# Three streams of local layers instead of two, with the shorter stream memory and a new merge order

**Trace summary.** One profiled execution on the slowest core, in us unless ns is written; L12 is line 12 of the kernel. 1 busy time (PEld: TensorE's weight loads), 2 busy tenths in 40 slices (PEclk: granted clock), 3 DMA queues, 4 the chain that ended last, 5 costly groups with the idle time before them and its releaser, 6 DMA issues.

```text
span 1258.6 us, 23985 instructions
## 1 busy us (share of the span) xinstructions
PE 1020.1 (81%) x8124; PEld 521.6 (41%) x8124; DVE 950.0 (75%) x1945; ACT 919.7 (73%) x2782; POOL 507.8 (40%) x578
## 2 busy tenths in 40 slices
PE   2677877896887888878687988897898887889897
PEld 2232233332532343334235535544654553464473
DVE  3789887888679878977786588577668769857855
ACT  1799879887977798798757757755766765785684
POOL 5112162225312531432067256335726725643750
PEclk8699989998998899999989998998999899899999
DMA  6542214041130231310001101101101100110110
GB/s 203 166 132 67 67 34 123 9 127 39 35 93 17 76 89 35 92 38 2 9 0 36 27 1 31 31 9 38 31 2 30 30 11 9 30 31 1 30 32 17
DMA packets 28008, 59.17 MB, mean 47 GB/s; under 512 B 6192, under 2 KB 6384, under 8 KB 26736
## 3 DMA queue, kind: packets, MB, share of 16 engines
q1 hardware_dynamic: 27120, 56.33, 16.1%
q10 hardware_dynamic: 768, 1.31, 0.3%
HBM read 23.98 MB, written 18.87 MB: 34 GB/s over the span
## 4 chain that ended last, share of the span: by engine, by line
PE 31%; DVE 22%; ACT 11%; POOL 5%; issue 4%; ACTq 0%; DVEq 0%; POOLq 0%
PE psum L508 6%; PE psum L564 4%; PE psum L554 4%; DVE neg_max L1169 4%; PE psum L583 3%; ACT rot_work L978 3%; ACT E L885 3%; DVE rot_work L1236 3%; PE psum L543 3%; DVE work L1232 3%; DVE ss L1240 2%; POOL work L813 2%; PE psum L533 2%; PE psum L459 2%; PE psum L589 2%
## 5 line engine op out<-in xcount | busy, mean ns | idle before, releaser
L885 ACT ACTIVATE E<-psum,neg_max 128x512 f32<-128x512 f32 x512 | 349.0, 722 | 70.3 <-DVE neg_max L1169 52.4
L1169 DVE TENSOR_REDUCE neg_max<-psum 128x2 f32<-128x1024 f32 x256 | 308.2, 1215 | 54.8 <-PE psum L450 53.1
L805 POOL TENSOR_TENSOR work<-work,rot_work 128x512 f32<-128x512 f32 x128 | 162.6, 1271 | 182.4 <-DVE rot_work L1236 182.3
L978 ACT ACTIVATE rot_work<-psum,neg 128x128 f32<-128x128 f32 x512 | 185.7, 417 | 33.0 <-DVE neg L1258 23.5
L450 PE MATMUL psum<-v_rows,k_rows 64*128 64x512 f32 x512 | 129.0, 509 | 93.8 <-ACT E L885 64.6
L508 PE MATMUL psum<-wqkv_sb,hs 128*128 128x512 f32 x384 | 193.2, 644 | 8.9 <-DVE hs L1226 5.1
L818 POOL TENSOR_TENSOR rot_work<-rot_work,rz 128x512 f32<-128x512 f32 x128 | 132.8, 1043 | 166.7 <-DVE rz L1263 166.5
L783 POOL TENSOR_TENSOR qz<-qT,rz 128x32 f32<-128x32 f32 x128 | 30.9, 241 | 311.0 <-DVE rz L1173 306.5
L459 PE MATMUL psum<-E,qz 128*32 128x512 f32 x1024 | 147.9, 652 | 2.5 <-POOL qz L783 2.5
L450 PEld LDWEIGHTS psum<-v_rows,k_rows 64*128 64x128 f32 x512 | 52.0, 194 | 227.4 <-issue 101.0
L813 POOL TENSOR_TENSOR work<-work,rn 128x512 f32<-128x512 f32 x128 | 133.0, 1051 | 27.5 <-DVE rn L1128 27.3
(11 more groups left out here) (122 smaller groups left out, 1670.6 us busy)
## 6 DMA issues: line engine op xcount, KB each, us to landing
k_rows<-k_scr SPq DMA_DIRECT2D x128, 64.0 KB, 1.9
work<-v_al SPq DMA_DIRECT2D x16, 512.0 KB, 4.4
v_rows<-v_scr SPq DMA_DIRECT2D x124, 64.0 KB, 1.9
work<-v_al SPq DMA_DIRECT2D x16, 384.0 KB, 6.0
k_scr<-hi SPq DMA_DIRECT2D x16, 256.0 KB, 3.0
k_scr<-lo SPq DMA_DIRECT2D x16, 256.0 KB, 3.4
v_scr<-hi SPq DMA_DIRECT2D x14, 256.0 KB, 2.9
v_scr<-lo SPq DMA_DIRECT2D x14, 256.0 KB, 3.4
```

Source lines behind the costliest of these rows:

```text
L805: pool.tensor_tensor(qk[s][:, i, w, :], qk[s][:, i, w, :], sinp[s][:, n % 2, :], ALU.add).then_inc(rot_sum[s], 1)
L885: act.activation(E[:, (b * NG + g) % E_RING, 2 * half + m, :], pair[:, m], ACT.Exp, bias=neg_max[:, n, m:m + 1], accum_out=z[:, n, m:m + 1 ...
L978: last = act.activation(pr[s][:, u % PR_SLOTS, w, :], bank[:, 2 * W * w:2 * W * (w + 1)], ACT.Exp, bias=neg2[s][:, u, w:w + 1], accum_out= ...
L1169: dve.tensor_reduce(neg_max[:, n, :], pair, AX.X, ALU.max, negate=True).then_inc(max_ready, 1)
```

**Old kernel.**

| what | value |
|---|---|
| time, median of three runs | 1259.12 us |
| the profiled execution: its own time | 1260.61 us |
| its span in the trace | 1258.6 us |
| PE (TensorE matmul) busy | 1020.1 us, 81% |
| DVE (VectorE) busy | 950.0 us, 75% |
| ACT (ScalarE) busy | 919.7 us, 73% |
| POOL (GpSimd) busy | 507.8 us, 40% |
| mean busy share of the DMA queues q1 and q10 | 16.1% and 0.3% |

**Task.**

```python
x = L0_attn_x                                   # (8, 512, 128), f32
sa, ca, ga, sb, cb, gb = modulation(silu(L0_c) @ L0_wmod)
h = layernorm(x) * (1 + ca) + sa
q, k, v = (h @ W + b).reshape(b, 16, 8, 512)    # three projections
attn = softmax(einsum('bhdt,bhds->bhts', k, v) * temperature)
x = x + ga * einsum('bhdt,bhts->bhds', q, attn).reshape(b, 512, 128)
h = layernorm(x) * (1 + cb) + sb
for l in range(2):
    q, k, v = split(shift_token(h) @ wqkv[l])           # 8 heads of 64
    q, k = rotary_xpos(l2norm(q) * qs[l], l2norm(k) * ksc[l])
    h = h + local_attention(q, k, v) @ wo[l]            # each window of 64 sees itself and the one before
    a, g = split((layernorm(shift_token(h)) * lg[l] + lb[l]) @ w1[l] + b1[l])
    h = h + (a * gelu(g)) @ w2[l] + b2[l]
x = x + gb * h
```

**Change tried.** The streams become three: `x` takes batches 0, 1, 2, 5, `y` takes 3, 6 and `z` takes 4, 7. Both `y` and `z` begin in the place of the global attention; `z` also keeps its `y` and `hs` in the place of the inputs of batches 0 and 1, and so waits until `x` has finished these two. To make room, each stream holds half as large a `work` tile: two of the four query tiles lie in the buffer of transposed probabilities and the two others take the slots of key tiles 0 and 1, so that their rotary waits until those key tiles have been transposed; the heads' outputs are written over the transposed queries; and the feed-forward products lie in the buffer of the values. The gates of the global attention and its weights move into the memory that is released with it. The order strings and the bank string are new. Counting their letters up to the last `a`:

| engine | pieces of x beside a, before | after | pieces of local layers after a, before | after |
|---|---|---|---|---|
| PE | 188 | 127 | x 282, y 282 | x 249, y 188, z 188 |
| DVE | 176 | 120 | x 259, y 261 | x 228, y 174, z 174 |
| ACT | 176 | 119 | x 264, y 264 | x 233, y 176, z 176 |

A batch of local layers is 94 pieces on PE, 87 on DVE and 88 on ACT. On PE, 112 pieces of x and y stand between the last `a` and the first `z`.

```diff
-STREAMS = 2
-BATCHES = [[0, 1, 2, 4, 6], [3, 5, 7]]
+STREAMS = 3
+BATCHES = [[0, 1, 2, 5], [3, 6], [4, 7]]
+
+GIVEN = 2
...
 def merge(streams, order):
     for c in order:
-        next(streams["axy".index(c)])
+        next(streams["axyz".index(c)])
...
-            r["y"], r["hs"] = one("y", [D, T]), one("hs", [D, T])
+            if s == STREAMS - 1:
+                r["y"], r["hs"] = (x_sb[:, b].rearrange("p j f -> p (j f)") for b in BATCHES[0][:GIVEN])
+            else:
+                r["y"], r["hs"] = one("y", [D, T]), one("hs", [D, T])
             r["rot_work"] = one("rot_work", [P, 4, INNER])
-            r["work"] = one("work", [P, 2 * J * INNER])
+            r["work"] = one("work", [P, J * INNER])
...
-        y_tensors = stream_tensors(ctx, 1)
+        later_tensors = [stream_tensors(ctx, s) for s in range(1, STREAMS)]
...
-        qk = [w[:, :].rearrange("p (i w n) -> p i w n", i=J, w=2) for w in work]
-        v_sh = [w[:, J * INNER:].rearrange("p (i n) -> p i n", i=J) for w in work]
-        oT = [w[:, 0:PAIRS * T].rearrange("p (c t) -> p c t", c=PAIRS) for w in work]
+        v_sh = [w[:, :].rearrange("p (i n) -> p i n", i=J) for w in work]
...
-        up = [[w[:, (4 + n) * T:(5 + n) * T] for n in range(3)] for w in work]
+        up = [[v[:, n, :] for n in range(3)] for v in v_al]
...
+        oT = qT2
...
+        def qk_of(s, i, w):
+
+            if w == 0 and i < PT_SLOTS:
+                return prT[s][:, i].rearrange("p w n -> p (w n)")
+            i = i if w else i - PT_SLOTS
+            return work[s][:, INNER * i:INNER * (i + 1)]
+
...
         def enter_wait(eng, s, k):
             if s and k == 0:
                 a_over(eng)
+                if s == STREAMS - 1:
+                    eng.wait_ge(out_ready[0], GIVEN)
...
                         for i in range(J):
+                            if i >= PT_SLOTS:
+                                b_heads(s, k, l, i - PT_SLOTS, 1)
+                                yield
                             b_project(s, k, l, i, 0)
                             yield
-                        for w in (1, 0):
-                            for i in range(J):
-                                b_heads(s, k, l, i, w)
-                                yield
+                        for i in range(J - PT_SLOTS, J):
+                            b_heads(s, k, l, i, 1)
+                            yield
+                        for i in range(J):
+                            b_heads(s, k, l, i, 0)
+                            yield
...
                 dve.wait_ge(sq_ready[s], (k * L + l) * 2 * J + n + 1)
+                if w == 0 and i >= PT_SLOTS:
+                    b_see(dve, s, k, ("kT", l, i - PT_SLOTS))
+                elif w == 0 and l == 0:
+                    passed(dve, stored[s], 16 * k)
                 bank, free = b_see(dve, s, k, ("qk"[w], l, i))
...
-            merge([a_stream(), b_stream(0), b_stream(1)], ORDER["DVE"])
+            merge([a_stream(), b_stream(0), b_stream(1), b_stream(2)], ORDER["DVE"])
```

More of the change, by code:

```diff
@@ L69 @@
         "aaaaaaaaaaaaaaaaaaaaaaaaaaaaaaaaaaaaaaaaaaaaaaaaaaaaaaaaaaaaaaaaaaaaaaaaaaaaaaxaaaaaaaaaaaaaaaaaaaaa"
[L70 to L78, removed]
@@ L79 @@
-        "yyyyyyyxyyyxyyxxxyyxxxxyxxyxyyxxyxyxyyxyyyxyyyyxyxxxxyyxxxyyyxxyxyxxyxxxxxxxyyyyyyyxxyxyyyyyyyyxyyxx"
-        "xxyyxyxyyxxxxyxyxxyyyxyxxyyxyyyyyyxxyyyxxyyyxyyxxxxxyxxxyxyyyyyyyy"
+        "aaaaaaaaaaxaaxxxxxxaxaaxxaaaaaaaxxaaaaxxxxaaaaaaaaaaaaaaaxxxxaaaaaaaaaaaaaaaaaaaaaaaaaaaaaaaaaaaaaaa"
+        "aaaaaaaaaaaaaaaaaaaaaaaaaaaaxxaaaxaaxaaaaaaaaaaaaaaaaaaaaaaaaaaaaaxxxaxaxxaaaxxaaaxaaaaxxaaaaaaxaaax"
+        "aaaaaaxaaaaxaxaxaaaxxxxxaaaaaaxaaaaaxxaaxxxxaxxaxaaaaaaaaaaxxaaxxxaxaaaaaaaaaxxaxxaaaaxxaaaxxxxaxxxa"
@@ new lines @@
+        "aaxxxaaaxxxaaaaxaxaaaxaaaaaxxxxaaxaxaxaaxaaaaaaxaaaaaaaaaaaaaaxaaaxxxaxxxxxaaaaaxxaaaaaaaaaaaxaxaxxx"
+        "xaaaaaaaaaxxxaaxaaaaxxaaaxxaaaxxxaxxaxxxaxxxxxyxyyyyyyyxyyxxxxxxyxyyxxxxxxxxxxyyyyxxxxxxyyyyxyxxxyxx"
+        "yyyxxyxxxxxyxyxxyyxxxyyxxyyyxyyxxxxxxyxxyxyyyyyyxzyzzzzzzzzzzxxxxxxzzxxzzzzxxyyyyyyyyzzzzyzxxxxxxyzz"
+        "zzzzzzxxxzzxzyyzzzxzxzxxxzxyxyyxxyzxxzzxzzzzxyzxxyzxzzxzzxzzzzzyyxyxxxxxxzzxzzzzyyxxxxxyxzzxyyyzxzxx"
+        "zyyyyxxzzyyxyxxxyzzzyzzzyzzzxyxxxzzzxzxzyxxxzyyyyyyzxxyzzyzxxxzxzzyzyyzxxyxxyyyyxyzxzzzxzzyyzzzzxzxx"
@@ L81 @@
+        "xxxxyyxyyxyyzzzzzzxxxxzxzxzzxzyzyyyxxzyxzxyzzzyyzzxxzzyzyyxzzxzxyyzyyxzyyxyzyxxyxyzxzzzyxxzzzxzxyxxy"
+        "xxzzzzzzzzyyxxxyyyxzxxyxzxyzzxzyzzzyyyyxyyyxxyxxzxxzzzxzzyyyyyyzxxxzxzzxxxzxyxyxyzzyyzzxxzyxxxxyyzyy"
+        "yzxyxyxxyyzxxzyzxyyxxxxyzxyxyxxzyxzzzzzzyxxxyyxyxyyxyzyxzyxxxxxxxx"
     ),
@@ L83 @@
         "aaaaaaaaaaaaaaaaaaaaaaaaaaaaaaaaaaaaaaaaaaaaaaaaaaaaaaaaaaaaaaaaaaaxaaaaaaxaaaaaaaaaaaaaaxaaaaaaaaaa"
[L84 to L92, removed]
@@ L93 @@
-        "xyxyxyyyxyyyxyyyxxyxxyxyxyyyxyxxxxxyyxyxyxyxyyyyyyyxyxxyxxyxxyxyxxxxxxxyyyxxyxyyyyyyyyxyyxyyyyxyxxyx"
-        "yxyyxyxxyxxyyyyy"
+        "aaaaaaaaaaaaaaxaaaxaaaxaaxxaxxaaaxaaaxaaaxaaaaaaaxaxaaaaaxaaaaaaaaaaaaaaaaaaaaaaaaaaaaaaaaaaaaaaaaaa"
+        "aaaaaaaaaaaaaaaaaaaaaaaaaaxxaxxxxaaaaxaaaaaaaaaaaaaaaaaaaaaaaaaaaaaaxxxxaxxxaaaxxxaaaxaaaaaxaaaaaaax"
+        "aaaxaxaaaaaxaxaaaaaaaaxxxxaaaxaaaaaaaxaxaaxaxaaxaxaaaaaxxaaaxaaxaaaxaaaxaaaaaaxaaaaxxaaaxxxxaxxxaaxx"
+        "xxaxxxxaaaxxaaaxaaxxaaxaaxaaaaaxaxaaxaaxaaaaaaxaaaaaxaaaaaxaaaaxaaaxaaxxaaaaxaxaaxaaaaxxaaaaaaaxxaxa"
@@ new lines @@
+        "aaxaaaaaaxaaaaaxxaxxaaxxxaaaxxaxxxxxxxxaxyxyxxxyxyxyyyyyxxxyyxxyxxxxxxxxyxyyxxxyyyxyyxxyyyxxxxyxyxxx"
+        "xxxxyyyxxxyyxxyyyxyxxyxyxyyxxyxyxxxzyxzyyxzyyzzzzzzzzxxzzxzxzxxxxyzyzzxzyyzzzxzyxyzzxyzzzyzzzzzxzyzx"
+        "zxxxxxxzzxzxxxzxxxyyxxxyxzzzzzxzxzxxxzxzyzzzzxxxyzxyxyzyzyyyzxxxyxyyxzyyxzzxyzxyyyyxzzzyyzxxzzxyzzzz"
+        "zyyzzzyzxzxxzyxxxxzxzxzxzyyyxxxyyyxxyzzzxxxyzxyzzxyzxyzyxyxzxzxyyzzyxxxzzxzzxxzxzyxzyzxyxyxzzzzzyzzx"
+        "yxxyzyyzyyzzzxxyzzzzzyzxyzyyyzyyxzxyyyxyzzyzyxzyyxxxyxxxzzzyxzzxxxxxxxzzzzzxxxyyyxzxyyxzzxxyxzxzyzyz"
@@ L95 @@
+        "yxyyxxzyyxzzxzzyzzyzxyxzzyxzxzxxzzyzxxyyzzyzyyyxxyxyyxzyyzyyyxyyxxyzxxxxyzzxyxxxxxzyxzxyyxxxyxyzzzxx"
+        "xxyyxyxzyzyxxxxx"
     ),
     "ACT": (
[L97 to L105, removed]
@@ L106 @@
-        "xxxyxxxyxxyxxyxxxyxyyyyyyyxyyyxxxxyyxxxxyyyyxxxyyxxyyyxxyxyyyyyxyxyyyxxyyyyxyyxxyxyyy"
+        "aaaaaaaaaaaaaaaaaaaaaaaaaaaaaaaaaaaaaaaaaaaaaaaaaaxaaaaaaxaaaaaaaaaaaaaaaaaaxaaxaaaxxxaxxxxaaxaxxaaa"
+        "axxaaaxxxaaaaaxxaaaaxxxxaaaaaaaaaaaaaaaaaaaaaaaaaaaaaaaaaaaaaaaaaaaaaxxaxaxxaaaxaaaaaaaaaaaaaaaaaaxx"
+        "xaxxaaxxaaxaaxaxaaaaaaxaaaaxaxaaaaxaaxaaaaxaaaxxaxxxxxxaxaxaaaaxxaaxxxaaaaxxaaaxxaxxaaaaxxaxaxxxxxax"
+        "xxaxaxxaxaxaaaaxaxaxaaxaaaaaaaaaaaaxaaaxaxaaxxaxxxaxxxaaxaxaxaaaaxaaxaxxxaaxxaaaaxaxaxxaaaxxxxxxaaaa"
@@ new lines @@
+        "xxxxxxxxxxyyxyyxyyyyyxyyyxyyyxyxxxxxxxxxyxxyyxxxyxyxyxxyyyxxyxxyyxxxyyxxxyyxxxxxyxyxxyyxxyyyxyyxxyxy"
+        "yyxzxxzzyzzzzzzzzzzxzxxxzzxxzxzzxyyxzzyyxxzzzzyyxyxzzxxxyyyzzzzxxyzzzzxxzzxzzxyyzzxxxxzxxxzxyxxyyzxx"
+        "yyxzxyzxxyzzzxzzzxzzzyyxzzxzzyzxzzyyzxxxxyyxyxzzxzyzyxzxyxxyzzyxxyyyzxyxxzzyzxxzzzzzyzxzzxxxzzyxxxyz"
+        "xxxxzyzxxzxyxxyyxyyxyxxzyyyyyzzzxzzzzxyyyzzzxxzzyyzyyyzzzxzzxxzzxxxzyxzyxzzxyzyyyzxxzzxzyzyyxxyyyzzz"
+        "zzxzxzzyyzyzyxxxyyxxyyzxyyxxzxzyxxzyxxxxzyxxxxxzzzzzzzzyxxxzxxyzzyxzzzyzxzyyyyxyyzzyxyzzzyzxzyyyzyzx"
@@ L107 @@
+        "yxxzzzxyyxzxxzxyxyzyzxyxzzxyyxxxxyyyyxzzyyyyzxxxxxyzyxxyyxxxyxzxyxxxzxyxzxxyzyxxyxxxx"
     ),
     "POOL": (
[L109 to L112, removed]
@@ L113 @@
-        "xxxxxxyxyxyxyxyxyyyxyyyxyxyyyyyyyyyyyyxxxxxxxxxxxxxxxxyyyyyxxyyyxxyyyxyxyyxyxyyyyyyyyyxxxxxxxxxxxxxx"
-        "yxyyxyyyyyyyxxyxyyxyyyxxyxyyyxyyyy"
+        "aaaaaaaaaaaaaaaaaaaaaaaaaaaaaaaaaaaaaaxaxaxaxxxaxxaxxxaaxaaaxxaxxaaaaaaaaaaaaaaaaaaaaaaaaaxxaxaaaaaa"
+        "aaaaaaxxxaxaxaaaaaaaaaaaaaaxxaaxxaxaaxxxxxxaxaaxxxxaaaaaxxxxaxxxaxaaaaaaaaaaaaaaaaxaxxaxaxaxxaxxaxax"
+        "xaxxaxxaaaxaxxaxaxxxaxyyyyyyyyyyyxxxxxxxxxxxyyxyyyxxxxyyyxxxyxxxyxyxyyzzzzzzzzzzxxzzxxzzzzxxxxxxyyzx"
+        "yyzxzyzxxxzxzyyzzyyyyxxxxxxyxyyyyxzzzzzzzzzzzyzyyzzxxzxzxyyxxzxyyxxxyxzzxzxxxxzzzzxxxxxxxxyyyyzzyyzz"
@@ L115 @@
+        "yyyyzzzzzzzzyyzzzzxyyyyxzxzxxzyyzxxyzxzxxzxzyyyxyxxyxxxxxxxxzzzzxxzzzzzyzzzyyzzyzzyyyyyyzyzyzxxzyyyx"
+        "xyxzzxxxxxyyzxxyyxxxxyzyyxxyxxxxxx"
     ),
     "SP": (
-        "aaaaaaaaaaaaaaaaaaaaaaxaaaaaaaaaaaaaaaaaaxaaaaaaaaaaxaaxaaaaaaaaaaaaaaaaaaxxxyxyxyxyxyxyxyxyxy"
+        "aaaaaaaaaaaaaaaaaaaaaaaaaaaaaxaaaaaaaaaaaaaaaaaaaaaaaaaaaaaaaxaaaaaaaaaxaxyxxzxyzxyzxzyxzyxzyx"
     ),
@@ L121 @@
     "0123424024024023502350135023550224602640240240240240254024602450424602402402402402024062450140264623"
[L122 to L131, removed]
+    "0340364013456022042002406234052042042042042052045204520402460240240240240240246204135024502450235024"
+    "5024605240520154250235024602450246024660314603601630562402340621346260302402464016205135135602642042"
+    "0642605450243503256052604010351300412140134013502350240240624601206504135123530530522301562042046230"
```

(56 more changed lines are left out.)

**Effect.** The edit saved 4.9% of the run time.

The kernel takes 1195.94 us (median of four runs, 1194.6 to 1199.53) against 1258.82 us before on the same chip: a ratio of 0.9505, 95% interval 0.9484 to 0.9527, or 62.9 us less.

The account below looks back on a forecast made before the run. ACT was taken as closest to its limit in the first stage, PE, with dependency gaps, as busiest in the second. The terms 570 + 125 + 529 gave 1224 us, perhaps some 10 less; predicted 1221 us, range 1188 to 1256.

Parts of the forecast that it names:

- the mechanism: Second stage: PE, busy 84%, idles on dependencies inside two streams; a third stream has independent work for such gaps.
- 570 us for the first stage: First stage: its end, near 570 us, after about 0.65 of a batch of local layers is removed.
- 125 us for the part of the second in which two streams still run: Second stage: about 1.2 batches' worth of pieces, 105 us of PE at 84% busy, takes 125 us.
- 529 us for the part with three: Second stage: the remaining 487 us of PE work runs at about 92% busy, 529 us, ramp and tail included.
- the idle part: Second stage: PE's idle time is waits for scaled queries and keys and POOL's probabilities; PE busy 533.7 of 632 us.
- The step: First stage: 0.65 x 69 = 45 us less ACT work; at 84 to 88% busy, some 53 to 60 us.
- a further 10 us: First stage: some 10 us less if its pure stretches run as well as the one from 52 us on.
- 592 us of PE: Second stage: PE work of 6.65 batches, at 533.7 / 6 = 89 us a batch.
- The new waits: Query tiles' wait for transposed keys and third stream's for two finished batches: inside a stream, covered by two others.
- The strongest counter-case: Second stage: PE's gaps stay unfilled, 84% busy, 705 us; kernel about 1275 us; chance of slower by over 0.2%: 0.14.

**Why the prediction was right.**

The kernel took 1195.94 us where 1221 us was predicted with a range of 1188 to 1256 us; the direction and the mechanism were right. Its sum was 570 us for the first stage, 125 us for the part of the second in which two streams still run, and 529 us for the part with three, 1224 us in all. Measured were 562, 118 (to 680 us) and 514.3 us: every term was too long, and the gain forecast (38 us) is 0.6 of the one measured (62.9 us).

The kernel's stages are the time to the end of the global attention and the time from there on, in which local layers run alone. Two rules of ordering are spoken of below: greedy merges that start, of the pieces that are ready, one of the stream with most work left; the second has durations read closer from the traces. They reorder the second stage alone. The "old kernel" is the kernel before with its second stage in the first rule's order.

**The main cause is the third stream.** With the memory layout and the first stage of the kernel after and 6.65 batches of local layers left, two streams took 1360.56 us and three 1275.60 us when one rule ordered both, and 1338.54 against 1246.06 us by a second rule: 85.0 and 92.5 us. The second stage fell by 83.8 us under the first rule, 52.1 of it idle time of PE and 31.7 busy time, and by 95.2 us under the second, 60.7 and 34.5. The prediction argued the idle part from the second stage of the kernel before, where PE was busy for 84% and waited inside the streams for POOL's scaled keys, queries and probabilities. Those two waits were 40.1 of PE's 73.0 idle us between 700 and 1200 us, and 7.2 of 38.1 in the kernel after from 680 to 1150 us, where three streams run. PE is busy there for 91.9% of the time, and for 81.6% of the stretch before it, with two streams.

**Moving work out of the first stage is where the time shows, but not what pays for it.** The attention ended 65.6 us earlier, and the second stage kept its length (632.3 against 631.1 us) with 0.65 of a batch more in it. Done with two streams, the shift lost: in one and the same rule's orders, two streams with the new layout and the shift took 1360.56 us and the old kernel 1327.67 us. Its first stage was 62.9 us shorter and its second 94.5 us longer. At the old kernel's price in that order (702.1 / 6 = 117.0 us a batch) the moved work accounts for 76 us of this; the other 18 us are the smaller buffers, the uneven split of 3.65 and 3 batches, or the draw of the order, which were not taken apart.

**First stage: predicted to end near 570 us, measured 562.** The step took 45 us of work off ACT, the busiest engine there, divided by a busy share of 84 to 88%, and gave 53 to 60 us. The division gives 51 to 54 us, and so an end at 573 to 576 us; part of the nearness of 570 to 562 is luck. ACT's work between 92 us and the end fell by 42.5 us (451.07 to 408.54), as predicted, but its idle time fell too, from 84.4 to 61.5 us, together 65.5 us. ACT is now 86.9% busy there. The prediction had 8 to 15 us of idle time go with the work, and 23.0 us went; it named a further 10 us only as possible. ACT's waits for the row maxima of the attention fell from 31.4 to 25.3 us, and its four largest waits inside local layers from 22.3 to 9.9 us. The order of this stage is new too, and what of the fall is its doing was not taken apart.

**Second stage: predicted 654 us, measured 632.3.** The term that was mis-sized is the work of 6.65 batches, put at 592 us of PE from 89 us a batch. It measured 567.7 us, 85.4 us a batch. The busy share was nearly as forecast: 592 / 654 = 90.5% predicted, 89.8% measured. Without the fall of the price the stage would have been 592 / 0.898 = 659 us. In the part with three streams PE was forecast at 92% and was busy for 91.6% (471.3 of 514.3 us, to the end); in the part with two it was forecast at 84% with 105 us of work, for 1.2 batches where the order string has 1.15, and had 81.6% with 96.3 us.

**Why a batch costs less PE time.** The granted clock of the stage rose from 0.95 to 0.98, and its levels are 1.2 and 2.4 GHz, so more of it was at 2.4 GHz. By the clock alone 89.0 us would become 89.0 x 0.95 / 0.98 = 86.3 us, which is 2.7 of the 3.6 us a batch. The other kernels fit: PE's time per batch multiplied by the granted clock lies between 83.2 and 84.9 us in all eight rows, while the time itself runs from 85.4 to 93.8 us.

| second stage | PE busy share | granted clock | PE us per batch | us per batch |
|---|---|---|---|---|
| three streams, the change's order | 89.8% | 0.98 | 85.4 | 95.1 |
| three streams, second rule | 85.6% | 0.95 | 87.7 | 102.5 |
| two streams, the kernel before | 84.6% | 0.95 | 89.0 | 105.2 |
| three streams, first rule | 82.5% | 0.94 | 88.5 | 107.2 |
| two streams, old kernel, first rule | 80.1% | 0.89 | 93.8 | 117.0 |
| two streams, new layout, second rule | 79.6% | 0.91 | 92.9 | 116.8 |
| two streams, new layout, first rule | 77.8% | 0.91 | 93.2 | 119.8 |
| z left out, x and y as they stood | 77.6% | 0.90 | 93.8 | 120.8 |

Each row is the stage's span and PE busy time, divided by 6 batches for the kernel before and the old kernel, 4.65 with z left out and 6.65 otherwise; "z left out" is the kernel after without the local layers of batches 4 and 7. Where one rule ordered both, going from two streams to three raised the clock from 0.91 to 0.94 and from 0.91 to 0.95. So filling gaps was paid twice: idle time went, and the matmuls that stayed got shorter. One gap in the kernel after shows the order of events. PE was busy for 9.51 of 12 us and then for 6.59 of 12, and the clock of the second stretch is 0.58; with PE busy again for 11.81 of 12 us it is 0.99:

```profile
924.00:936.00 12.00, 11.90 (x33) 4.61 (x33) 11.83 (x25) 9.66 (x16) 7.15 (x7) 1.00 0.01 1
936.00:948.00 12.00, 9.51 (x44) 5.08 (x42) 11.83 (x28) 5.66 (x13) 10.66 (x10) 1.00 0.06 23
948.00:960.00 12.00, 6.59 (x13) 2.93 (x14) 11.38 (x25) 4.28 (x8) 6.28 (x6) 0.58 0.00 0
960.00:972.00 12.00, 11.81 (x135) 7.63 (x137) 8.13 (x17) 10.19 (x33) 10.50 (x11) 0.99 0.42 96
```

The Trainium skill, TensorE: Matmul & The Clock Gate, in "HAM oscillation — how this bites in real kernels", says of a matmul kernel that waits for DMA between bursts that it falls back to the slower clock and starts the next burst cold. The fall to 0.58 behind a pause agrees, though these pauses are waits for other engines. The table agrees at its ends, 89.8% busy at 0.98 and 77.6% at 0.90, but not row by row: the old kernel has 80.1% at 0.89 and two streams under the second rule 79.6% at 0.91.

**The new waits were covered, as argued.** The prediction held that the rotary of the last two query tiles, which now waits for transposed keys, and z's late entry would be covered by the other streams. In the second stage none of DVE's idle time ahead of the rotary ended with those transposes; what ended it was the squares from ACT, 12.8 us in all. Stream z enters on DVE 2.2 us after the output of x's second batch starts (682.5 and 680.3 us), with DVE at work between, and PE's waits for normalized tiles around the entry, from 680 to 692 us, add up to 2.9 us.

**The strongest counter-case did not come, but it names a real danger.** The prediction's strongest way to a slower kernel was a fixed order that leaves PE at 84% busy, with 705 us for the second stage and 1275 us for the kernel. The kernel with three streams in the first rule's order is near that: 82.5% busy, 712.8 us and 1275.60 us. The change's own order is worth 79.7 us over that rule and 50.1 us over the better one; the order of the kernel before is worth 68.7 us over the first. Measured in the first rule's orders on both sides, the whole change gains 52.1 us (1327.67 to 1275.60) of the 62.9; the remaining 11 us lie in the orders, and whether the change's order is better made or three streams merely leave more to choose from stays open. No order as well made as the change's own was had for two streams in the new layout, so what the third stream is worth there was measured only under the two rules.

**What to carry to other kernels.**

When one engine is at 80 to 85% and its gaps are dependencies inside a stream, ask how many independent streams share it. Here a third stream was worth 85.0 and 92.5 us under two rules of ordering. Moving work from one stage into another paid only once the gaps there could take it: the move made the kernel 32.9 us slower with two streams and 52.1 us faster with three, both against the old kernel under the same rule of ordering. To make room for the third stream each stream's `work` buffer was halved, at the price of a wait inside every layer; with three streams that wait did not show, and what it costs with two was not measured by itself. With a fixed order, compare stream counts only through orders made in the same way: a poor order cost 50 to 80 us, nearly as much as the stream was worth.

**What the runs showed that was not expected.**

- The price of a batch of local layers on PE isn't a constant. It ran from 85.4 to 93.8 us with the same matmuls, as the granted clock of the stage ran from 0.98 to 0.89 or 0.90. A sum that carried busy time from the kernel before into the denser one was 4% too high (24 us of 592).
- Leaving two of the 6.65 batches out of the second stage made it 70.4 us shorter (632.3 to 561.9), and PE's busy time fell by 131.6 us (567.7 to 436.1), less than the 171 us that two batches cost: the ones that stayed got dearer (93.8 us each at a granted clock of 0.90).
- The busy share of matmuls understated the gain of the second stage. It rose from 84.6 to 89.8%, by 6%, while the time per batch fell from 105.2 to 95.1 us, which is 11% more batches in the same time: the matmuls had become shorter as well. The Trainium skill, Perfetto Trace Analysis, in "Identifying the Most-Contended Engine", warns that matmul busy time is a poor measure of how near a kernel is to its limit, and names the share of weight loads and the arithmetic done per time instead. The trace agrees that it misled, here through the clock, but its loads rose no more than its matmuls: 49.5 to 52.8% of the stage (312.23 of 631.10 and 334.01 of 632.30 us), by 7%.
